# A transformer layer with experts: the largest expert's slots last, its readings split, one-hots over all partitions

## Chip, core and metric

The kernel runs on one core of one Trainium2 chip. The metric is the device time of the program in microseconds. Times in the trace count from the first instruction of the profiled execution. TensorE is PE, VectorE DVE, ScalarE ACT, GpSimd POOL, and SyncE SP; SP does nothing but start DMAs and wait.

## What is computed

16 sequences of 128 tokens with 256 channels: an embedding with a layer norm, one attention layer, and a layer of eight experts of which each token takes the best two. Cut to what matters here:

```python
emb = W_word[src] + W_pos[:seq_len][None, :, :] + W_seg[seg]
out = (emb - mu) * rsqrt(var + LN_EPS) * gamma + beta
...
scores = xf @ W_gate + b_gate
topk_val, topk_idx = jax.lax.top_k(scores, TOP_K)                # 2 of 8
onehot = jax.nn.one_hot(topk_idx, N_EXPERTS)
w = jnp.einsum('nk,nke->ne', topk_val, onehot)
h = relu(jnp.einsum('nd,edh->neh', xf, W1) + b1)
y = jnp.einsum('neh,ehd->ned', h, W2) + b2
out = jnp.einsum('ned,ne->nd', y, w)                             # and the residual
```

The kernel does not compute all experts for all tokens. It sorts tokens by expert and computes only what was chosen.

## The kernel before

**Tiles.** A tile is one sequence, 128 tokens on 128 partitions; two tiles are a pair, and there are eight pairs. All engines run a loop over pairs in which each does a different stage of several pairs (embedding, attention, projection, routing). The order within an engine is the order in which the code is written, and semaphores tie the engines together.

**Start.** The segment rows of the first three pairs don't come by gathers. SP loads the segment ids (`seg_ids`) and the table of 3 rows (`seg_table`) onto 3 partitions, DVE compares the ids with the partition's number (`seg_one_hot`, L1005), and TensorE multiplies one-hots and table (`segment_rows`, L674) on top of the position rows (L673). DVE adds the product to the gathered words (L1030). SP's DMAs go out in the order in which they are written: token ids, position rows, `seg_ids`, `seg_table`, and more behind them.

**Routing.** For each pair, `route` finds the two best experts and `seen` and `chosen`, counts of tokens per expert. TensorE's `before` (L590, L592) turns them into the number of earlier tokens of the same expert; DVE's `places` (L1204 to L1211) makes `dest` of them, the row of each token in `x_rows` in HBM, where each expert has its own region. POOL scatters the rows (L441), four DMAs for a pair. W1 and W2 are cut into a high and a low part for the products; ACT makes the high parts (`high_weights`) and DVE the low ones (`low_weights`, L1011), W1's in four pieces in the last four turns of the loop in which there is routing, ahead of `places`.

**Table.** After the last pair, DVE works out how many tiles of 128 rows each expert has, and from that the list of slots. A slot is one tile of one expert. There are 39 in the program (16 x 2 + 7), experts in ascending order, and behind them spare slots on padding rows. `slot_row` says where a slot's rows lie, `slot_col` where its weights lie; engines read them into registers (SP in L341, PE and DVE in L72). `ring_wait` (L1296) says how many slots of each of four buffers must have been sent before all slots of experts 0 to 6, and before all slots, are in HBM. Then come W2's low parts and the gates in the order of the visits (`swapped`, `gates`).

**Slots.** SP loads a slot into one of four buffers (L344), at first four, then each when its buffer is free (`next_slot`: slot transposed, `to_row` worked out). PE transposes (L752), ACT and DVE make high and low parts (L817, L1314), PE multiplies by W1 (L488 to L490), DVE adds the bias (L1335) and works out `to_row` (L1338), the row in `y_rows` of each token. The row depends on whether the slot's expert is the lower one of the token's two (first visit) or the higher one (second visit): `slot_x[.., D+1]` holds the lower one's number and is compared with `slot_e`. Then a second product, the second bias (L1355), and POOL sends the result (L470).

**Tail.** SP reads `ring_wait` into eight registers (L367), waits for the slots of experts 0 to 6 (L372), and reads the first visits back in four DMAs of 512 KB (L378); it waits for all slots and reads the second visits in eight DMAs of 256 KB (L381). DVE mixes them into `h` with 2 x 16 operations (L1362) once its slot loop is over, and ACT writes `out` in eight DMAs (L985).

## Time and profile before

| what | us |
|---|---|
| median of three timed runs | 274.25 (273.88 to 275.31) |
| profiled execution, its own time | 270.21 |
| span of the profiled execution | 268.4 |
| from DVE's last addition in the slots to the end | 19.85 |
| PE busy | 235.2 (88%) |
| DVE busy | 212.0 (79%) |
| ACT busy | 129.0 (48%) |
| POOL busy | 125.6 (47%) |

The span runs from the first instruction to the last. A busy share is a mean over stages: PE is full in the slots and idle in the tail. So the stages are read one by one: what is it that ends last, and what waits for it.

### The profile page before, as it was taken

How to read it: one execution, taken by the hardware profiler on the slowest of the kernel's cores; microseconds unless marked ns; L12 is line 12 of the kernel's file. 1: busy time of each engine (PE TensorE's matmuls, PEld its weight loads, DVE VectorE, ACT ScalarE, POOL GpSimd, SP SyncE). 2: the span in 40 equal slices, each digit the busy share in tenths (PEclk: the TensorE clock that was granted, in tenths of full speed). 3: DMA queues.
4: the chain of work that ended last, by engine and by line, in shares of the span. 5: the costliest groups of instructions: out<-in, count | busy, mean ns of one | idle time of the engine just before them, and what ended most of it. 6: DMA issues, size and time to landing. Idle time of an engine off the chain costs nothing.

```text
span 268.4 us, 6012 instructions
## 1 busy us (share of the span) xinstructions
PE 235.2 (88%) x1474; PEld 159.4 (59%) x1482; DVE 212.0 (79%) x719; ACT 129.0 (48%) x263; POOL 125.6 (47%) x125
## 2 busy tenths in 40 slices
PE   7979979999999999999799899699999999999000
PEld 3433526464656465755456444499999999998000
DVE  2597768988999999959736779588788888888594
ACT  1022686888787968877663300234343333442000
POOL 4355565565668761606062573025445454545200
PEclk9999999999999999999999999999999999999855
DMA  6547555636943320201020237244445545541998
GB/s 202 189 155 197 167 105 141 163 75 182 313 77 98 46 75 4 79 0 60 22 79 7 74 115 201 79 118 110 131 126 151 130 111 124 156 130 45 281 364 302
DMA packets 28505, 34.79 MB, mean 130 GB/s; under 512 B 3828, under 2 KB 25977, under 8 KB 28220
## 3 DMA queue, kind: packets, MB, share of 16 engines
q1 hardware_dynamic: 17900, 18.83, 24.7%
q0 software_dynamic: 6576, 11.84, 16.6%
q10 hardware_dynamic: 4000, 3.77, 4.2%
q8 instruction: 14, 0.23, 0.4%
q14 instruction: 15, 0.12, 0.2%
HBM read 21.92 MB, written 13.42 MB: 132 GB/s over the span
## 4 chain that ended last, share of the span: by engine, by line
PE 37%; issue 26%; POOL 18%; DMA 8%; DVE 5%; ACT 3%; SPq 1%; DVEq 0%; POOLq 0%
POOL x_rows L441 10%; PE ps L488 6%; PE ps L489 6%; PE ps L490 6%; POOL h L387 5%; PE ps L664 4%; DMA qst<-x_rows 3%; POOL rstd L414 3%; PE ps L752 3%; DVE h L1362 3%; DMA prob<-y_rows 2%; PE ps L773 2%; PE ps L542 2%; PE ps L559 2%; DMA x_rows<-rows,dest 2%
## 5 line engine op out<-in xcount | busy, mean ns | idle before, releaser
L470 POOL DMA_INDIRECT y_rows<-yd,to_row x39 | 38.4, 984 | 48.2 <-DVE yd L1355 46.9
L441 POOL DMA_INDIRECT x_rows<-rows,dest x32 | 31.5, 983 | 32.2 <-DVE dest L1211 24.4
L830 ACT ACTIVATE prob<-ps,rn 128x512 f32<-128x512 f32 x64 | 38.7, 687 | 8.9 <-remote 8.2
L817 ACT ACTIVATE xT_hi<-ps 128x256 fp32r<-128x256 f32 x39 | 15.0, 385 | 40.9 <-PE ps L752 40.9
L681 PE MATMUL ps<-blank 128*128 128x512 f32 x64 | 32.5, 644 | 1.4 <-DVE blank L993 1.4
L488 PE MATMUL ps<-w_hi,xT_hi 128*128 x78 | 25.4, 326 | 0.6 <-ACT xT_hi L817 0.6
L488 PE MATMUL ps<-w_hi,yT_hi 128*128 x78 | 25.1, 322 | 0.1
L965 ACT ACTIVATE yT_hi<-ps 128x256 fp32r<-128x256 f32 x39 | 15.0, 386 | 21.1 <-PE ps L773 20.6
L1314 DVE TENSOR_TENSOR xT_lo<-ps,xT_hi 128x256 fp32r<-128x256 f32 x39 | 16.6, 425 | 10.7 <-ACT xT_hi L817 10.0
L414 POOL TENSOR_TENSOR rstd<-var_e,half 128x2 f32<-128x2 f32 x16 | 12.2, 764 | 27.3 <-DVE var_e L1022 27.2
L387 POOL DMA_INDIRECT h<-w_word,widx x16 | 21.9, 1369 | 6.6 <-issue 3.7
L664 PE MATMUL ps<-wq,xT 128*128 128x384 f32 x64 | 22.0, 487 | 0.8 <-ACT xT L817 0.8
L489 PE MATMUL ps<-w_lo,xT_hi 128*128 x78 | 22.0, 282 | 0.0
L490 PE MATMUL ps<-w_hi,xT_lo 128*128 x78 | 22.0, 282 | 0.0
L490 PE MATMUL ps<-w_hi,yT_lo 128*128 x78 | 22.0, 281 | 0.0
L489 PE MATMUL ps<-w_lo,yT_hi 128*128 x78 | 21.9, 281 | 0.0
L681 PEld LDWEIGHTS ps<-blank 128*128 128x128 f32 x64 | 12.2, 205 | 13.2 <-issue 11.5
L1017 DVE BATCH_NORM_STATS2 bn<-h 128x6 f32<-128x256 f32 x48 | 18.0, 417 | 0.4
L542 PE MATMUL ps<-qT,kT 32*128 32x512 f32 x128 | 18.3, 640 | 0.0
L1346 DVE SCALAR_TENSOR_TENSOR yT_lo<-ps,yT_hi 128x256 fp32r<-128x256 f32 x39 | 16.6, 424 | 1.4
L387 POOL DMA_INDIRECT h<-w_seg,sidx x10 | 16.3, 1626 | 3.0 <-issue 1.8
L752 PE MATMUL ps<-cf,qst 128*128 128x128 f32 x78 | 15.4, 279 | 2.3 <-DMA qst<-x_rows 2.2
(139 smaller groups left out, 559.9 us busy)
## 6 DMA issues: line engine op xcount, KB each, us to landing
qst<-x_rows SPq DMA_DIRECT2D x39, 129.0 KB, 2.4
w_lo<-w SPq DMA_DIRECT2D x4, 1024.0 KB, 5.7
biases<-b SPq DMA_DIRECT2D x2, 1024.0 KB, 7.2
prob<-y_rows SPq DMA_DIRECT2D x4, 512.0 KB, 5.7
later<-y_rows SPq DMA_DIRECT2D x8, 256.0 KB, 7.1
out<-h ACTq DMA_DIRECT2D x8, 256.0 KB, 3.1
h<-w_pos SPq DMA_DIRECT2D x2, 512.0 KB, 3.6
x_rows<-pad_rows SPq DMA_DIRECT2D x1, 903.0 KB, 13.7
```

What stands on the lines that cost most here:

```text
L387: nc.gpsimd.indirect_dma_start(out=h[:, t, :], out_offset=None, in_=table, in_offset=bass.IndirectOffsetOnAxis(ap=idx[:, t:t + 1], axis=0) ...
L414: nc.gpsimd.tensor_tensor(out_ap, in_ap, half[:, 0:2], ALU.pow).then_inc(done, 1)
L441: nc.gpsimd.indirect_dma_start(out=x_rows, out_offset=bass.IndirectOffsetOnAxis(ap=dest[:, t, k:k + 1], axis=0), in_=rows[:, t % (2 * RBUF ...
L470: nc.gpsimd.indirect_dma_start(out=y_rows, out_offset=bass.IndirectOffsetOnAxis(ap=to_row[:, t:t + 1], axis=0), in_=slot_y[:, n, :], in_of ...
L488: nc.tensor.matmul(out_ap, ah, bh, start=k == 0, stop=False)
L489: nc.tensor.matmul(out_ap, ah, bl, start=False, stop=False)
L490: last = nc.tensor.matmul(out_ap, al, bh, start=False, stop=k == n - 1)
L542: nc.tensor.matmul(bank(S_BANK + g), kT[r, a, :], qT[r, a, :], start=True, stop=False)
L664: last = nc.tensor.matmul(ps[:, QKV_BANK + a, 0:QKV], xT[:, k, a, :], wq[:, k, :], start=(k == 0), stop=(k == KC - 1))
L681: nc.tensor.matmul(bank(ZERO_BANK), blank[:, 0:P], blank[:], start=True, stop=True)
L752: last = nc.tensor.transpose(ps[:, SX + b, k * P:(k + 1) * P], slot_x[:, n, k * P:(k + 1) * P], ident)
L830: nc.scalar.activation(prob[:, a, g, :], bank(S_BANK + g), ACT.Exp, scale=rn[:, p % 2, c:c + 1]).then_inc(probs_ready[a], 1)
```

## The change

Four edits.

1. **Segments.** `seg_ids`, `seg_one_hot` and `seg_table` lie on 128 partitions instead of 3. The ids are loaded to all of them, the table is cleared by DVE and then filled in its 3 rows, and the products have 128 rows of which 3 count.
2. **Largest expert last.** At pair 5 (`COUNTED`) TensorE also writes the number of tokens that each expert has in the first five pairs. DVE finds the expert with the most (`last_expert`). The table leaves it out of the ascending order and puts its slots behind all others. A first visit is now one to the expert whose turn comes first. `bounds` (slots of all but the last expert, and of all) takes the place of two entries of `ends`. The comparison in `to_row` needs one more step: ACT squares a difference for each slot (`codes`), and DVE compares the square with `code_0`. ACT's loop over slots is written out. The swaps for the gates have three more operations.
3. **Readings.** SP reads `ring_wait` into its registers between the first four slot loads and the loop over the others. Of the four readings of first visits, the last two also wait until DVE has finished all 39 slots.
4. **Low parts.** The last two of W1's four low parts come after `places` (and after `last_expert`) instead of ahead of it.

```diff
+COUNTED = 5
...
-        seg_ids, seg_one_hot = prob_f[0:SEGS, 0:early].bitcast(I32), prob_f[0:SEGS, early:2 * early]
-        seg_table, pos_rows = y[0:SEGS, 0, :], h[:, SEQS - 1, :]
+        seg_ids, seg_one_hot = prob_f[:, 0:early].bitcast(I32), prob_f[:, early:2 * early]
+        seg_table, pos_rows = y[:, 0, :], h[:, SEQS - 1, :]
...
-            sp.dma_start(seg_ids, seg_rows.partition_broadcast(SEGS)).then_inc(seg_rows_in, 16)
-            sp.dma_start(seg_table, w_seg).then_inc(seg_rows_in, 16)
+            sp.dma_start(seg_ids, seg_rows.partition_broadcast(P)).then_inc(seg_rows_in, 16)
+            sp.wait_ge(blank_ready, 2)
+            sp.dma_start(seg_table[0:SEGS, :], w_seg).then_inc(seg_rows_in, 16)
...
             for s in range(XBUF):
                 load_slot(first_rows[s], s)
+            sp.wait_ge(ring_steps, RING_STEPS)
+            sent = [sp.value_load(ring_wait[0:1, c:c + 1], min_val=16, max_val=16 * RINGS) for c in range(2 * YBUF)]
...
-            sp.wait_ge(ring_steps, RING_STEPS)
-            sent = [sp.value_load(ring_wait[0:1, c:c + 1], min_val=16, max_val=16 * RINGS) for c in range(2 * YBUF)]
-
...
             for c in range(VISIT_DMAS):
+                if c == VISIT_DMAS // 2:
+                    sp.wait_ge(slot_out_ready, SLOTS)
...
+                if p == COUNTED:
+                    last = nc.tensor.matmul(ps[:, PLACE_BANK, 2 * EXPERTS:3 * EXPERTS], cb[:, B_ONES:B_ONES + P], seen[:, 0, :],
+                                            start=True, stop=True)
...
+            def codes(s):
+
+                nc.scalar.activation(code[:, s:s + 1], slot_x[:, s % XBUF, D + 1:D + 2], ACT.Square,
+                                     bias=code_by[:, s:s + 1]).then_inc(code_ready, 1)
+
...
+            V.memset(seg_table, 0.0).then_inc(blank_ready, 1)
...
+                if p == COUNTED:
+                    V.tensor_copy(cnt_0[:], ps[:, PLACE_BANK, 2 * EXPERTS:3 * EXPERTS]).then_inc(last_steps, 1)
+                    dve.wait_ge(last_steps, 1)
...
-                if 0 <= i - 7 < PIECES:
-                    low_weights(w1_f, i - 7, i - 6)
+                if PAIRS - 1 <= i <= PAIRS:
+                    low_weights(w1_f, i - PAIRS + 1, i - PAIRS + 2)
...
+                if i - 4 == COUNTED:
+                    last_expert()
+                if PAIRS < i <= PAIRS + 2:
+                    low_weights(w1_f, i - PAIRS + 1, i - PAIRS + 2)
...
+            V.tensor_tensor(tiles[:], all_tiles[:], not_last[:], ALU.mult).then_inc(table_steps, 1)
+            V.tensor_reduce(bounds[:, 1:2], all_tiles[:], AX_X, ALU.add).then_inc(table_steps, 1)
...
-                    V.scalar_tensor_tensor(to_row[:, n:n + 1], slot_x[:, m % XBUF, D + 1:D + 2], slot_e[:, m:m + 1],
+                    dve.wait_ge(code_ready, m + 1)
+                    V.scalar_tensor_tensor(to_row[:, n:n + 1], code[:, m:m + 1], code_0[:, m:m + 1],
```

Where the instructions stand. DVE, routing of pairs 5 and 6, rows of before from the count of pair 6 to the routing of pair 7 (`seen` is the count, `w_lo` the low part, `sco` the first operation of the next routing):

```order
L1199 TENSOR_TENSOR seen<-seen,chosen 128x8
L1011 TENSOR_TENSOR w_lo<-w_lo,w_hi 128x1024
L1204 TENSOR_TENSOR place<-ps,cf 128x16
L1207 TENSOR_TENSOR picked<-pick,place 128x32
L1209 TENSOR_REDUCE destf<-picked 128x4
L1211 CAST dest<-destf 128x4
L1172 TENSOR_TENSOR sco<-ps,bg 128x16
```

The same place on DVE in the changed kernel:

```order
L1227 TENSOR_TENSOR seen<-seen,chosen 128x8
L1235 TENSOR_TENSOR place<-ps,cf 128x16
L1238 TENSOR_TENSOR picked<-pick,place 128x32
L1240 TENSOR_REDUCE destf<-picked 128x4
L1242 CAST dest<-destf 128x4
L1039 TENSOR_TENSOR w_lo<-w_lo,w_hi 128x1024
L1200 TENSOR_TENSOR sco<-ps,bg 128x16
```

The low part has moved from ahead of the four operations of the places to behind them.

SP, before, from the last slot load to the readings; `qst` is the slot buffer, `prob` and `later` take the visits (two of the eight register loads are shown):

```order
L344 DMA qst<-x_rows 128x258
L367 TENSOR_LOAD ring_wait
L367 ISA x2
L367 TENSOR_LOAD ring_wait
L367 ISA x2
```

SP in the changed kernel, from the load of slot 3 to the loop over the other slots (the last two of the eight register loads are shown):

```order
L364 DMA qst<-x_rows 128x258
L379 TENSOR_LOAD ring_wait
L379 ISA x2
...
L379 TENSOR_LOAD ring_wait
L379 ISA x2
L381 UNCONDITIONAL_BRANCH
L381 ISA
L361 TENSOR_LOAD slot_row
L361 ISA x2
L368 REGISTER_ALU
L364 ISA
L364 DMA qst<-x_rows 128x258
```

The eight register loads stand between slot 3 and the load of slot 4 now, where before the loop followed at once.

## Rows read from the trace of the kernel before

**Rows 1.** The page's TensorE clock in 40 slices, tenths of full speed.

```profile
PEclk9999999999999999999999999999999999999855
```

**Rows 2.** Stretch at the start: length, busy PE, PEld, DVE, ACT, POOL, clock, DMA, GB/s.

```profile
3.00:6.00 3.00, 3.00 (x5) 1.16 (x4) 0.00 (x0) 0.00 (x0) 2.08 (x2) 1.00 1.01 331
```

**Rows 3.** Timeline of DVE at the start: start, us, instruction, idle before.

```profile
6.48 0.84 DVE L1005 TENSOR_SCALAR prob<-prob,cf 3x768 f32<-3x768 int32 x1 [4.07 <-DMA y<-w_seg]
10.15 0.69 DVE L1030 TENSOR_TENSOR h<-h,ps 128x512 f32<-128x512 f32 x1 [2.83 <-PE ps L674]
```

**Rows 4.** Timeline of DVE, routing of pairs 6 and 7.

```profile
152.00 1.23 DVE L1011 TENSOR_TENSOR w_lo<-w_lo,w_hi 128x1024 fp32r<-128x1024 f32 x1
153.14 0.17 DVE L1204 TENSOR_TENSOR place<-ps,cf 128x16 f32<-128x16 f32 x1
...
153.80 0.17 DVE L1211 CAST dest<-destf 128x4 int32<-128x4 f32 x1
155.53 0.18 DVE L1172 TENSOR_TENSOR sco<-ps,bg 128x16 f32<-128x16 f32 x1 [1.56 <-PE ps L576]
...
158.26 0.17 DVE L1211 CAST dest<-destf 128x4 int32<-128x4 f32 x1
```

**Rows 5.** Timeline of POOL: first scatters of pair 6 and of pair 7.

```profile
154.25 0.96 POOL L441 DMA_INDIRECT x_rows<-rows,dest  x1 [1.63 <-DVE dest L1211]
...
159.31 1.01 POOL L441 DMA_INDIRECT x_rows<-rows,dest  x1 [0.30 <-issue]
```

**Rows 6.** Timeline of TensorE: second product of the count of pair 6.

```profile
152.18 0.17 PE L592 MATMUL ps<-seen,cb 128*128 128x16 bf16 x1
```

**Rows 7.** Timeline of DVE: end of the table, of the swaps, first slot.

```profile
161.82 0.18 DVE L1282 TENSOR_SCALAR slot_r<-slot_e 128x39 f32<-128x39 f32 x1
162.03 0.20 DVE L1284 SCALAR_TENSOR_TENSOR slot_row<-slot,slot_r 128x39 int32<-128x39 f32 x1
162.15 0.18 DVE L1286 TENSOR_SCALAR slot_col<-slot_e 128x39 int32<-128x39 f32 x1
...
169.02 0.19 DVE L1311 TENSOR_REDUCE gates<-swap_a 128x16 f32<-128x32 f32 x1
171.00 0.97 DVE L1314 TENSOR_TENSOR xT_lo<-ps,xT_hi 128x256 fp32r<-128x256 f32 x2 [1.78 <-ACT xT_hi L817]
```

**Rows 8.** Chain of work that ended last, start of the slots: start, us, what.

```profile
163.16 4.52 DMA x_rows<-rows,dest
...
167.91 0.36 SPq L344
...
173.55 0.33 SPq L344
...
175.34 2.78 DMA qst<-x_rows
...
178.16 0.44 PE ps L752 x2
```

**Rows 9.** Register loads by line: duration ns min/median/max, first and last start.

```profile
L72 DVEq TENSOR_LOAD <-slot_col x1: 995/995/995, 169.0 to 169.0; - x1
...
L367 SPq TENSOR_LOAD <-ring_wait x8: 264/266/625, 238.7 to 243.0; - x8
```

**Rows 10.** Timeline of SP: readings of the first visits.

```profile
247.67 2.09 SPq L378 DMA_DIRECT2D prob<-y_rows  x4
```

**Rows 11.** Timeline of DVE: last addition of the slots, and the mixes.

```profile
248.13 0.42 DVE L1355 TENSOR_TENSOR yd<-ps,biases 128x256 f32<-128x256 f32 x1 [0.50 <-PE ps L490]
251.51 3.25 DVE L1362 SCALAR_TENSOR_TENSOR h<-prob,gates,h 128x256 f32<-128x256 f32 x8 [2.96 <-DMA prob<-y_rows]
```

**Rows 12.** Stretches of the slots and of the tail, columns as in rows 2.

```profile
220.00:240.00 20.00, 20.00 (x167) 19.47 (x166) 17.22 (x53) 7.98 (x21) 10.12 (x11) 1.00 0.53 136
240.00:248.00 8.00, 7.85 (x63) 7.23 (x61) 6.51 (x19) 2.43 (x7) 4.54 (x5) 1.00 0.18 69
...
256.00:260.00 4.00, 0.00 (x0) 0.00 (x0) 4.00 (x11) 0.00 (x0) 0.00 (x0) 0.50 1.10 365
```

More of the change, by code:

```diff
@@ L172, in attention_moe_program @@
         ends = sb("ends", [P, EXPERTS])
+        big = sb("big", [P, EXPERTS])
+        cnt_0 = sb("cnt_0", [P, EXPERTS])
+        not_last = sb("not_last", [P, EXPERTS])
+        all_tiles = sb("all_tiles", [P, EXPERTS])
+        spare_0 = sb("spare_0", [P, 1])
+        big_i = sb("big_i", [P, EXPERTS], U32)
+        last_e = sb("last_e", [P, 1])
+        last_8 = sb("last_8", [P, 1])
+        bounds = sb("bounds", [P, 2])
+        tiles_l = sb("tiles_l", [P, 1])
+        spare = sb("spare", [P, SLOTS])
+        spare_by = sb("spare_by", [P, 1])
+        code_by = sb("code_by", [P, SLOTS])
+        code_0 = sb("code_0", [P, SLOTS])
+        code = sb("code", [P, SLOTS])
+        turn_of = sb("turn_of", [P, SEQS, TOPK])
         slot_e = sb("slot_e", [P, SLOTS])
@@ L1004, in _ @@
             dve.wait_ge(table_in, 16)
-            V.tensor_scalar(seg_one_hot, seg_ids, cf[0:SEGS, C_ROW:C_ROW + 1], None, ALU.is_equal).then_inc(seg_picked, 1)
+            V.tensor_scalar(seg_one_hot, seg_ids, cf[:, C_ROW:C_ROW + 1], None, ALU.is_equal).then_inc(seg_picked, 1)
             def low_weights(parts, c, high):
@@ L1262, in _ @@
             dve.wait_ge(table_steps, 1)
-            V.tensor_reduce(tiles[:], over[:], AX_X, ALU.add).then_inc(table_steps, 1)
+            V.tensor_reduce(all_tiles[:], over[:], AX_X, ALU.add).then_inc(table_steps, 1)
+            dve.wait_ge(table_steps, 2)
+            dve.wait_ge(last_steps, LAST_STEPS)
+            V.tensor_tensor(tiles[:], all_tiles[:], not_last[:], ALU.mult).then_inc(table_steps, 1)
+            V.tensor_reduce(bounds[:, 1:2], all_tiles[:], AX_X, ALU.add).then_inc(table_steps, 1)
@@ L1278, in _ @@
+            V.tensor_tensor(tiles_l[:], bounds[:, 0:1], bounds[:, 1:2], ALU.subtract).then_inc(table_steps, 1)
+            dve.wait_ge(table_steps, 11)
             V.tensor_reduce(slot_0[:], past_n[:], AX_X, ALU.add).then_inc(table_steps, 1)
-            dve.wait_ge(table_steps, 8)
+            V.scalar_tensor_tensor(slot_e[:], past[:, :, EXPERTS - 1], last_8[:], slot_e[:], ALU.mult,
+                                   ALU.add).then_inc(table_steps, 1)
+            dve.wait_ge(table_steps, 14)
@@ new lines, in _ @@
+            dve.wait_ge(table_steps, 16)
+            V.scalar_tensor_tensor(slot_r[:], slot_0[:], float(P), slot_r[:], ALU.mult, ALU.add).then_inc(table_steps, 1)
+            dve.wait_ge(table_steps, 19)
+            V.scalar_tensor_tensor(slot_row[:], spare[:], spare_by[:], slot_r[:], ALU.mult,
+                                   ALU.add).then_inc(table_steps, 1)
+            V.tensor_scalar(code_by[:], slot_e[:], last_e[:], -0.5, ALU.add, ALU.mult).then_inc(code_steps, 1)
+            V.tensor_scalar(code_0[:], slot_e[:], last_e[:], 0.5, ALU.subtract, ALU.mult).then_inc(code_steps, 1)
```

75 lines of the change are left out of this document (49 added, 26 removed).

## Prediction, made before the changed kernel had run

> **What bounds the kernel now.** The times come first: the median of three timed runs is 274.25 us, the profiled execution took 270.21 us with a span of 268.4 us. All sums below are differences of the span, and the difference is put on the median. Nothing on the page says why the profiled execution is 4.04 us shorter than the median; a rival below takes that up. The clock row of the page shows TensorE at its upper level, 2.4 GHz, until the expert products end [rows 1].
>
> Read by stages, four things set the end in turn. First the start: DVE builds the segment one-hots only when the little table has landed, and the embedding of pair 0 waits for the products made with them; the attention stages hang on that [rows 2, 3]. Second the end of the routing: POOL writes the rows of the last two pairs, one scatter every 1.28 us without a gap, and the last one lands 4.52 us after its start; then SP loads the first slots [rows 5, 8]. Third the slots: the transposes of slot 5 start when its load has landed, at 178.16, and from there TensorE is full (20.00 of 20 us in a stretch, [rows 12]). Fourth the tail, from DVE's last addition at 248.55 to the end at 268.4, 19.85 us: the two halves of the results are read back (4 MB), mixed in by DVE (32 operations), and written out (2 MB) [rows 10 to 12].
>
> **The start: seg_ids over 128 partitions.** Before, the load of seg_ids brings 9 KB, and the table behind it is there when the one-hots start, at 6.48 [rows 3]. Now the same load brings 384 KB, 0.384 MB more ahead of the table in SP's queue. The DMA engines are full just then: share 1.01 at 331 GB/s [rows 2]. If all of the added bytes go ahead of the table, it is later by 0.384 MB / 331 GB/s = 1.16 us. Lower bound 0 (the table overtakes them); upper bound 2.3 us, if SP's queue has only half of the engines while ScalarE's weight loads are in flight. I take 1.1, as the full engines are what the row shows. The one-hot operation stays at 0.84 us, since a partition still holds 768 elements. The added clearing of the table and SP's wait for it lie ahead of this, in the 4.07 us in which DVE waits. Nothing later hides the delay: the residual addition of pair 0 starts when the products are there, 2.83 us after the one-hots [rows 3].
>
> The Trainium skill, "DMA: Bandwidth & Descriptors", section "Queues, rings and completion order", says that a DMA engine takes turns between the queues that have work for it. By that rule the upper bound would hold while the weight loads last, and the sum would be 1.2 us higher. No row here separates the two.
>
> **Routing end: the last low parts later.** At pair 6 DVE cuts the low part of W1 (1.23 us) and then works out the places; dest is complete at 153.97, and POOL starts 0.28 us later [rows 4, 5]. Now the places come first and wait only for the count, whose last product ends at 152.35 [rows 6]. From 153.14 to 153.97 the four operations took 0.83; started at about 152.4 they end at 153.2, and POOL starts at 153.5 instead of 154.25. Its four scatters of pair 7 would follow at 158.6, but their own dest, complete at 158.43 as before, lets them go at 158.7 instead of 159.31: 0.6 us gained. The moved part ends at about 154.4, under DVE's wait of 1.56 us ahead of the routing of pair 7 [rows 4]. At pair 5 the same move, the copy of the count and the six small operations that find the largest expert, about 1.4 us by the prices below, are bounded by 0 and 0.3 us: DVE waits for TensorE behind them. I take 0. W1's low parts are needed only by the first slot, 15 us later.
>
> **Tables, codes and swaps on DVE.** The table has 8 operations more, the codes 4, the swaps 3. From start to start a dependent small operation costs 0.21 us and an independent one 0.12 [rows 7]. In the table three lengthen the chain and five are packed beside others; I count 0.7 us until slot_col is there (162.33 before), so the first row numbers are in SP's registers under the last scatter's landing, as before. Codes 0.7 and swaps 0.6: in all 2.0 us. DVE finished at 169.21, had its registers at about 170.3 after a load of 0.995 [rows 7, 9] and waited for the first slot until 171.00. Now it is ready at 172.3, 1.3 us after that.
>
> **Eight register loads ahead of the slot loop.** SP's eight loads of ring_wait ran from 238.7 to 243.0, where nothing waited for SP: 0.61 us each, 4.9 us in all [rows 9]. Now they stand between slot 3 and slot 4. SP issues the first four loads 0.6 us earlier, from 167.3 to about 169.3 (0.36 us each and the gaps), then reads registers until 174.2. The row number of slot 4, which used to be read under a wait, costs about 1.1, so slot 4 is issued at 175.3 instead of 173.55, and slot 5 1.79 us later, as before, at 177.1 instead of 175.34. With the 2.78 us of its landing TensorE gets it at 179.9 instead of 178.16: 1.7 us late [rows 8]. DVE's lateness alone would give some 1.0 to 1.3 (TensorE waited 0.3 for this load); the two don't add. Bounds for the slots' shift: 0.9 (DVE alone, and a shorter landing) and 2.3 (a landing of 3.4). Since TensorE is full behind it, nothing of it is caught up. The 37 one-column squares on ScalarE are hidden: it is busy 7.98 of 20 us [rows 12]. They are bounded by 0 and 0.2 us on the whole.
>
> **The tail: half of the first readings early.** Evaluating the reference on its inputs gives tiles of 3, 1, 16, 1, 1, 11, 3, 1 for the experts: 37 slots, two spare. Before, expert 7 is last with one tile, so the first readings wait for the 36th slot's sending and are issued at 247.67 [rows 10]. Now expert 2 is last with 16, and the other 21 are long sent when SP leaves its loop. Two of the four readings (1 MB) pass during the last slots, where the DMA engines are 0.18 busy; the other two are issued when the last slot is done. DVE no longer waits 2.96 us [rows 11]: eight mixes take 3.25 us, the third reading lands about 3.8 us after its issue, and the mixes end 2.9 us earlier against the end of the slots. But the engines are full in the tail (share 1.10, 365 GB/s) [rows 12]. The bytes left are 1.05 MB fewer, 2.9 us, and start 0.9 us later against the slots' end (248.55 instead of 247.67): a gain of 2.0. I take 2.5, between the two.
>
> **Sum.** +1.1 (start) + 1.7 (slots, with the 0.6 of the routing in it) - 2.5 (tail) = +0.3 us: 268.7 of span, and 274.25 + 0.3 = 274.5 on the median. With the bounds: low 0 + 0.9 - 2.9 = -2.0, high 2.3 + 2.3 + 0.5 (count and squares) - 2.0 = +3.1, so 272.2 to 277.4.
>
> **Rivals.** (1) *The clock at the start.* The timed runs are 4.04 us longer than the profiled one. If in them TensorE falls to 1.2 GHz around the products of 3 rows, which use little of the array, full products could keep it at 2.4 GHz: 274.5 - 4.0 = 270.5. For it: the 4.04 us, which no row explains. Against it: the clock row shows the full level right there. The Trainium skill, "TensorE: Matmul & The Clock Gate", section "Part 1: The HAM clock gate", ties the clock to how busy TensorE has been. By that rule products of 3 rows without gaps keep it up as well as full ones, and the widening brings nothing; the clock row agrees. (2) *The early costs are hidden.* The table isn't held up (0) and slot 4 is late by DVE alone (+0.9): 0 + 0.9 - 2.9 = -2.0, 272.2. For it speak the bounds of the terms; against it, that two covers must hold at once. (3) *The register loads are dearer, and the kernel is slower.* The load of DVE's first registers took 0.995 us [rows 9], not 0.61. If SP's eight take 0.9 each in their new place, slot 4 is 2.3 us later still, and the time is 276.8. From 0.75 us per load on, the kernel is slower by over 0.5%. Against it: the pitch of 0.61 is of the same engine and the same eight loads.
>
> **Chances.** The forecast, with 272.9 to 275.6 as its own range: 0.47. Rival 1: 0.22. Rival 2: 0.11. Rival 3, with the half-speed queue of the start as a second way there: 0.20. A measurement of this kernel can tell about 0.5% (1.4 us) from no change. Faster by more than that: rivals 1 and 2, 0.33; within: 0.47; slower: 0.20. The range takes in most of rival 1 and the lower part of rival 3: 270.7 to 276.3.
>
> **What the profile after would show.** Start: the one-hots begin at 7.6 (6.5 if hidden, 8.8 at half speed). Routing: the last scatter starts 0.6 us earlier against that, at about 163.7. SP: eight register loads between the fourth and the fifth slot load, and the transposes of slot 5 about 2.8 us later than before, at 181.0. Tail: two readings issued during the slots, mixes directly behind the last addition, and 17.4 us from there to the end. I am wrong if the slots start earlier than before, if the clock was the matter, or if the early readings hold up the last slot loads.

## The result, and the profile after

| | median of its executions | shortest to longest | profiled execution | its span | its mean clock |
|---|---|---|---|---|---|
| before, beside the changed kernel | 274.44 us (14) | 269.68 to 275.98 | 270.21 us | 268.4 us | 0.970 |
| changed | 274.56 us (14) | 272.86 to 276.01 | 273.31 us | 271.4 us | 0.953 |

The predicted time was 274.5 us and the median is 274.56. The forecast of no change is wrong all the same: the ratio to before is 1.0091, with a 95% interval of 1.0052 to 1.0130, slower by more than the 0.5% that bounds "no change". Both numbers have to be understood together: the kernel before has executions of about 270.5 us and others of 272 to 276.5, the ratio leaves out those that are over 1.5% above its shortest (5 of before's 14 are left, and all of the changed kernel's), and the medians leave out none. The changed kernel has no short execution among its 14, and its median is that of the kernel before. Why is the subject of what follows.

The clock row of the changed kernel against [rows 1], in slices of 6.8 us:

```profile
PEclk9977999999999999999999999979999999999855
```

There are two falls that the execution of [rows 1] doesn't have, in slices 3 and 4 (from about 15 to 24 us) and at the first expert slots. The stretches behind the segment products (columns as in [rows 2]):

```profile
15.00:18.00 3.00, 0.00 (x0) 0.00 (x0) 2.73 (x11) 0.56 (x2) 2.02 (x3) 0.86 0.83 286
18.00:21.00 3.00, 1.64 (x5) 1.22 (x6) 2.71 (x10) 1.13 (x3) 1.28 (x2) 0.50 0.17 46
21.00:24.00 3.00, 3.00 (x6) 1.53 (x5) 1.17 (x5) 0.00 (x0) 2.18 (x2) 0.50 0.81 258
```

TensorE does nothing from 15 to 18 us and is then granted half, 1.2 GHz, for six microseconds. Its timeline shows why it is idle: the last blank product starts at 13.54 and the next work, the transposes of pair 0's normalised rows (L519), waits 4.03 us for ScalarE's `xn`. The projection (L689) then takes 4.55 us.

```profile
13.54 1.02 PE L706 MATMUL ps<-blank 128*128 128x512 f32 x2
18.59 1.12 PE L519 MATMUL ps<-cf,xn 128*128 128x128 f32 x4 [4.03 <-ACT xn L871]
20.48 4.55 PE L689 MATMUL ps<-wq,xT 128*128 128x384 f32 x8 [0.78 <-ACT xT L842]
```

VectorE at the start, to be laid beside [rows 3], and ScalarE's square of pair 0, the first work behind the projection:

```profile
7.51 0.62 DVE L1033 TENSOR_SCALAR prob<-prob,cf 128x768 f32<-128x768 int32 x1 [4.82 <-DMA y<-w_seg]
11.42 0.69 DVE L1058 TENSOR_TENSOR h<-h,ps 128x512 f32<-128x512 f32 x1 [3.29 <-DMA h<-w_word,widx]
```
```profile
25.07 0.70 ACT L894 ACTIVATE sq<-ps 128x640 f32<-128x640 f32 x1 [4.74 <-PE ps L689]
```

The square stood at 21.61 in the execution of [rows 1 to 3]. Of these +3.46 us, 1.27 are the later residual addition (11.42 against 10.15) and 2.19 the slow transposes and projection. From there to the routing the difference stays.

The row of the addition also says what it waited for: the gathered words (`h<-w_word,widx`), and not the products, for which it waited in [rows 3]. These are the last products of pair 0, before and changed:

```profile
8.69 0.70 PE L673 MATMUL ps<-h,cf 128*128 128x256 f32 x2
9.32 0.69 PE L674 MATMUL ps<-y,prob 3*128 3x256 f32 x2
```
```profile
9.22 0.59 PE L698 MATMUL ps<-h,cf 128*128 128x256 f32 x2
9.65 0.59 PE L699 MATMUL ps<-y,prob 128*128 128x256 f32 x2
```

They end at 10.01 and at 10.24. Before, the addition starts 0.14 us behind that, in the changed kernel 1.18 us. From the start of one pair of instructions to that of the next it is 0.62 us before and 0.43 us in the changed kernel.

The routing, VectorE first and POOL below it, against [rows 4] and [rows 5]:

```profile
156.49 0.17 DVE L1242 CAST dest<-destf 128x4 int32<-128x4 f32 x1
156.57 1.22 DVE L1039 TENSOR_TENSOR w_lo<-w_lo,w_hi 128x1024 fp32r<-128x1024 f32 x1
```
```profile
156.93 1.69 POOL L462 DMA_INDIRECT x_rows<-rows,dest  x1 [0.88 <-DVE dest L1242]
...
166.51 0.99 POOL L462 DMA_INDIRECT x_rows<-rows,dest  x1 [0.30 <-issue]
```

`dest` is ready earlier against its surroundings, but the scatter that it releases takes 1.69 us instead of 0.96, with the low part of W1 beside it.

The start of the slots, VectorE and TensorE (the second row is the transposes of slot 5):

```profile
175.47 0.76 DVE L1389 TENSOR_TENSOR xT_lo<-ps,xT_hi 128x256 fp32r<-128x256 f32 x2 [0.87 <-ACT xT_hi L842]
```
```profile
183.56 0.38 PE L777 MATMUL ps<-cf,qst 128*128 128x128 f32 x2
```

And SyncE's register loads, which now stand behind the load of slot 3; the load of slot 4 follows at 179.00:

```profile
L379 SPq TENSOR_LOAD <-ring_wait x8: 261/266/278, 173.1 to 177.4; - x8
```

The tail, against [rows 11]:

```profile
253.42 0.42 DVE L1431 TENSOR_TENSOR yd<-ps,biases 128x256 f32<-128x256 f32 x1 [0.49 <-PE ps L511]
253.76 3.24 DVE L1438 SCALAR_TENSOR_TENSOR h<-prob,gates,h 128x256 f32<-128x256 f32 x8
258.40 3.25 DVE L1438 SCALAR_TENSOR_TENSOR h<-prob,gates,h 128x256 f32<-128x256 f32 x8 [1.40 <-DMA prob<-y_rows]
```

The mixes no longer wait 2.96 us behind the last addition, though the third reading now costs 1.40. From the end of the slots to the end of the span it is 17.55 us, against 19.85.

Five marks cut the span into stages that can be compared between kernels: the square of pair 0 (S), the start of the last scatter (R), the transposes of slot 5 (T), the end of VectorE's last slot addition (E), and the end. In us:

| profiled execution | S | S to R | R to T | T to E | E to end | span |
|---|---|---|---|---|---|---|
| before, the one of [rows 1] | 21.61 | 141.55 | 15.00 | 70.39 | 19.85 | 268.4 |
| changed | 25.07 | 141.44 | 17.05 | 70.29 | 17.55 | 271.4 |
| difference | +3.46 | -0.11 | +2.05 | -0.10 | -2.30 | +3.0 |

### The profile page after: what moved, and what is told of

It is laid out like the page before. It is cut to its first block, busy times and chain, and to the rows that moved or that the text cites. A ratio compares the mean times of both kernels' runs of the same rounds, so it can differ in the third digit from the quotient of the medians.

```text
span 271.4 us, 5967 instructions
## 1 busy us (share of the span) xinstructions
PE 237.8 (88%) x1483; PEld 163.3 (60%) x1483; DVE 219.1 (81%) x743; ACT 136.1 (50%) x302; POOL 127.6 (47%) x125
## 4 chain that ended last, share of the span: by engine, by line
issue 34%; PE 27%; POOL 23%; DVE 9%; DMA 3%; DVEq 1%; ACT 0%; POOLq 0%; SPq 0%
POOL h L408 10%; POOL x_rows L462 7%; PE ps L509 7%; PE ps L511 6%; PE ps L510 6%; POOL rstd L435 6%; PE ps L777 3%; PE ps L798 3%; DVE h L1438 2%; DMA prob<-y_rows 2%; DMA qst<-x_rows 1%; DVE w_lo L1039 1%; PE ps L706 1%; ACT xn L871 0%; DVEq L74 0%
## 5 line engine op out<-in xcount | busy, mean ns | idle before, releaser
L462 POOL DMA_INDIRECT x_rows<-rows,dest x32 | 32.6, 1020 | 30.9 <-DVE dest L1242 23.1
L689 PE MATMUL ps<-wq,xT 128*128 128x384 f32 x64 | 23.8, 518 | 0.8 <-ACT xT L842 0.8
L1410 DVE TENSOR_TENSOR y<-ps,biases 128x256 f32<-128x256 f32 x39 | 16.5, 424 | 3.1 <-PE ps L511 2.4
L689 PEld LDWEIGHTS ps<-wq,xT 128*128 128x128 f32 x64 | 12.5, 205 | 8.5 <-issue 1.5
```

What stands on the lines that cost most here:

```text
L462: nc.gpsimd.indirect_dma_start(out=x_rows, out_offset=bass.IndirectOffsetOnAxis(ap=dest[:, t, k:k + 1], axis=0), in_=rows[:, t % (2 * RBUF ...
L689: last = nc.tensor.matmul(ps[:, QKV_BANK + a, 0:QKV], xT[:, k, a, :], wq[:, k, :], start=(k == 0), stop=(k == KC - 1))
```

## The experiments

**First the kernel before once more, and edit 1 by itself.** What stands below as "beside" is the kernel before, run again in turn with the experiments of a group on the same chip: 273.38 us median for the first four (270.49 to 276.44), 274.50 for the next four (269.75 to 276.45), 273.31 for the last four (271.83 to 277.24). The kernel before as its own experiment gives the scale of what is no difference. Its medians in these rounds lie up to 1.8 us apart (273.31 to 275.07), so a difference between medians of two groups of less than that says little.

> The kernel before, unchanged, to see the clock of each of its runs. Its timed runs lie at 272.4 to 276.0 us with two at 269.7 and 270.7; its profile was one of the short ones (270.2 us, mean clock 0.970). Theory A (in most runs TensorE falls to 1.2 GHz somewhere before the slots, and the first profile was an exception): most runs at 273 to 276 us with a mean clock of 0.94 to 0.955, and this profile, if it is one of those, shows a stretch at 0.5 ahead of 30 us or around the first slots. Theory B (the difference is not TensorE's clock): long runs with a mean clock of 0.97.

275.07 us median, ratio 0.9998 (0.9938 to 1.0057). Its profile fell on a long execution (275.87 us, span 274.0), and that is what made it useful: it shows what a kernel before is like that takes 275 us instead of 270. The clock row, then two stretches of TensorE alone (length, busy time, clock, DMA share, GB/s), its timeline, and ScalarE's square:

```profile
PEclk9957999999999999999999999779999999999755
```
```profile
12.00:15.00 3.00, 3.00 (x10) 0.87 0.76 256
15.00:18.00 3.00, 3.00 (x5) 0.50 0.30 66
```
```profile
13.46 0.69 PE L674 MATMUL ps<-y,prob 3*128 3x256 f32 x2
14.09 1.10 PE L673 MATMUL ps<-h,cf 128*128 128x256 f32 x2
15.12 1.22 PE L674 MATMUL ps<-y,prob 3*128 3x256 f32 x2
```
```profile
25.06 0.70 ACT L869 ACTIVATE sq<-ps 128x640 f32<-128x640 f32 x1 [5.24 <-PE ps L664]
```

The clock falls among the products of 3 and of 128 rows, at about 14.6 us, though TensorE is busy without a gap; it comes back at about 24.3. A second fall lies at the first slots. The marks are S 25.06, R 166.60 (141.54 behind S), T 17.48 behind R, E 70.26 behind T, and 19.7 of tail. So the long execution of before differs from the short one by 3.45 us in the start and 2.48 us from R to T, which is its whole 5.6 us (within 0.3). Its start ends at the same moment as that of the changed kernel, 25.06 against 25.07.

How common is each? Of the 79 executions beside the twelve experiments, 15 had a mean clock of 0.968 or more and took 269.75 to 270.88 us: 7 of 29 in the first group, 8 of 27 in the second, none of 23 in the third. So ratios of different groups can't be laid beside each other: those of the second group stand about a per cent above what the medians say, and those of the third are taken against a kernel before without short executions. Of the changed kernel's 14 none was above 0.956 or under 272.86 us. As the kernel before can show none in 23, the count alone doesn't prove that the short ones are lost; the traces have to say why.

Then everything but edit 1:

```diff
-        seg_ids, seg_one_hot = prob_f[:, 0:early].bitcast(I32), prob_f[:, early:2 * early]
+        seg_ids, seg_one_hot = prob_f[0:SEGS, 0:early].bitcast(I32), prob_f[0:SEGS, early:2 * early]
...
-            sp.wait_ge(blank_ready, 2)
-            sp.dma_start(seg_table[0:SEGS, :], w_seg).then_inc(seg_rows_in, 16)
+            sp.dma_start(seg_table, w_seg).then_inc(seg_rows_in, 16)
```

> The changed kernel with the segment ids, one-hots and table on 3 partitions again, all else as changed. Theory A (the wide products end sooner, TensorE then idles 4.0 us and its clock falls at the first projection): a profile without the stretch at half clock near 18 to 24 us, first residual addition at about 10.2 instead of 11.4, projection of pair 0 2.2 us quicker; 3.4 us shorter than the changed kernel in a run where the clock stays up, about 270 us. Theory B (only the DMA bytes cost): 1.1 us shorter, 273.4 us, and the clock falls all the same.

274.97 us, ratio 1.0057 (1.0001 to 1.0114). Neither theory's time came out (about 270, 273.4), and no execution was under 271.86 us or above a mean clock of 0.961: taking edit 1 back doesn't by itself bring the short executions back. On the medians edits 2 to 4 alone bring nothing. Its profile is of the long kind, with the fall among the products of 3 rows again (0.90 at 12 to 15 us, 0.50 from 15 to 24), the square at 25.14. So it doesn't test what the idle time behind wide products costs; the fifth experiment does.

And edit 1 alone, the same lines the other way round in the kernel before:

> The kernel before with the segments on 128 partitions and nothing else. Theory A: the products take 0.43 us instead of 0.62 each, TensorE idles 4 us ahead of the first transposes, the clock reads 0.5 at 18 to 24 us, and the attention starts 3.5 us later than in the first profile of before: 273.7 us and hardly any run under 272. Theory B: 1.1 us above before's median, 275.5 us, whatever the clock does.

275.43 us, ratio 1.0116 (1.0059 to 1.0173), and no execution under 274.77. TensorE's stretches (columns as in the last group of them):

```profile
12.00:15.00 3.00, 2.47 (x10) 1.00 0.67 220
15.00:18.00 3.00, 0.00 (x0) 1.00 0.78 261
18.00:21.00 3.00, 1.72 (x5) 0.58 0.16 44
21.00:24.00 3.00, 3.00 (x6) 0.50 0.87 265
```

The two stretches at 12 to 18 us now have the full clock, as the full products held it, but they are done early, TensorE is idle, and the clock falls at 18 instead of at 14.6. The square is at 25.69. The widening moved the fall and didn't remove it. The median is the second theory's number (275.5), the trace is the first theory's; the time alone would have named the wrong one.

The fourth of this group puts SyncE's eight register loads back behind its slot loop:

```diff
-            sp.wait_ge(ring_steps, RING_STEPS)
-            sent = [sp.value_load(ring_wait[0:1, c:c + 1], ...) for c in range(2 * YBUF)]
             whole = SLOTS - SLOTS % XBUF
...
+            sp.wait_ge(ring_steps, RING_STEPS)
+            sent = [sp.value_load(ring_wait[0:1, c:c + 1], ...) for c in range(2 * YBUF)]
             def wait_for_slots(k):
```

> The changed kernel with the eight register loads of ring_wait back behind the loop over slots. The readings stay split and early. Theory A (the loads hold up slots 4 and 5): slot 4 is issued under a wait again, the transposes of slot 5 come 0.7 us earlier (only DVE's lateness of 1.3 us is left), 273.8 us. Theory B (DVE's lateness alone sets the slots' shift): no difference, 274.5 us. In both the two early readings go out at about 5 us before the end of the slots.

274.27 us, ratio 1.0093 (1.0052 to 1.0133). R is at 166.88 and T at 184.04, 17.16 behind it, as in the changed kernel (17.05). The chain of its slots' start runs over VectorE: the gates end at 174.98, a register load of 0.82, then `xT_lo` at 175.85. Taken alone, the register loads cost nothing that shows.

**Filling TensorE's idle time.** If the idle time behind the wide products lets the clock fall, blank products in it must bring it back, although they add 3.5 us of work.

```diff
             for p in range(FIRST):
                 segment_rows(p)
-            zeros(1)
+            zeros(5)
```

> The changed kernel with five blank products of 128x512 behind the segment products in place of one: 3.5 us more of work for TensorE in the 4.03 us in which it stood idle (14.5 to 18.6). Theory (the widening only moves the fall of the clock: TensorE ends the wide products early, stands idle, and is granted 0.50 from 18 to 24 us): the clock row shows no 5 in the first slices, the first square of the layer norm behind pair 0's projection comes at about 22.9 instead of 25.07, and the median is about 272.3, 2.2 us under the changed kernel's 274.5. Rival (the start is held by the late table alone, the clock costs nothing there): the square stays at 25.0 and the median at 274.5. Second rival (the four added products are late themselves and hold up the first transposes): the first transpose moves past 18.6, and the time is 275 or more.

271.92 us, 270.88 to 273.56, ratio 1.0044 (1.0008 to 1.0080): 2.6 us under the changed kernel's 274.56, and no execution of the long kind. The clock row, a stretch, the projection and the square:

```profile
PEclk9999999999999999999999999989999999999955
```
```profile
18.00:21.00 3.00, 1.95 (x8) 1.00 0.17 52
```
```profile
14.27 4.46 PE L706 MATMUL ps<-blank 128*128 128x512 f32 x10
18.99 0.66 PE L519 MATMUL ps<-cf,xn 128*128 128x128 f32 x4 [0.27 <-ACT xn L871]
20.43 2.82 PE L689 MATMUL ps<-wq,xT 128*128 128x384 f32 x8 [0.78 <-ACT xT L842]
```
```profile
23.28 0.70 ACT L894 ACTIVATE sq<-ps 128x640 f32<-128x640 f32 x1 [3.00 <-PE ps L689]
```

The eight projection products take 2.82 us instead of 4.55, the transposes 0.66 instead of 1.12: 2.2 us for the clock. The square came 1.8 us earlier and not 2.2, as the residual addition of this execution stood at 11.82 instead of 11.42, again behind the gathered words.

> The kernel before with the segment one-hots and table over 128 partitions and five blank products behind them: edit 1 alone, with its idle time filled. Against the wide one-hots alone (275.43 us) it shows what the clock of the start is worth: theory 2.2 us or more, 273.2, with the one-hots still at 7.5 and the square of pair 0 at about 22.9. Against the changed kernel with the same five blank products it shows what the other edits (largest expert last, early readings, later low parts) bring: theory, between -1 and +1 us, since 2.3 us of the tail are paid back by VectorE being 1.24 us late at the first slot, a stretched scatter and the register loads. Rival (the other edits gain their 2.3 us): this kernel is 2 us slower than the changed kernel with the five products.

This is the same pair of edits on the kernel before:

```diff
-        seg_ids, seg_one_hot = prob_f[0:SEGS, 0:early].bitcast(I32), prob_f[0:SEGS, early:2 * early]
+        seg_ids, seg_one_hot = prob_f[:, 0:early].bitcast(I32), prob_f[:, early:2 * early]
...
-            zeros(1)
+            zeros(5)
```

271.82 us, 270.24 to 273.34, ratio 1.0022 (0.9983 to 1.0060). Two things follow. Against the wide one-hots alone (275.43, on another chip) the filled idle time is worth 3.6 us by the medians. That is more than the start's 2.2: in the two profiles R to T also went from 17.60 to 16.30, which the blank products don't explain. And against the kernel above (271.92), which has edits 2 to 4 besides, the difference is 0.1 us: with the start's clock taken out of the comparison those three edits bring nothing that the medians show. They do shorten the tail (19.5 here, 17.7 there), and something is paid elsewhere: from R to T it is 16.30 here and 17.16 there. The square is 0.9 us earlier here, as the addition stood at 10.92 and not at 11.82, behind the gathered words in both; that is no cost of the three edits. Without it the two profiles would leave them a gain of about 1 us, so how much of the tail's gain is paid back is known only roughly.

**Where the 2.3 us of the tail are paid.** First the gates, whose ten small operations stand on VectorE ahead of the first slot; here they go into the slot loop, one behind every second slot from slot 6 on:

```diff
+                if s >= 6 and s % 2 == 0 and (s - 6) // 2 <= SWAP_STEPS:
+                    swap_step((s - 6) // 2)
```

> The changed kernel with the ten operations that work out the gates (turn_of to gates) taken from ahead of the first slot and put into the slot loop, one behind every second slot from slot 6 on. Theory (VectorE's lateness at the first slot sets the slots' start): the low half of slot 0 starts 2 us or more earlier, at about 173.3 (as soon as the slot's rows are there) instead of 175.47, TensorE's idle time of 1.77 us ahead of the first product of a slot is gone, the clock stays up at the first slots, and the transposes of slot 5 start 0.5 to 2 us earlier; median 273.0. Rival (the slot loads behind SyncE's register loads set it): the transposes of slot 5 stay within 0.4 us of 183.56 against the first slot load, and the median is 274.3 to 275.5, since the operations then cost VectorE about 3 us inside the loop, where it is busy 55 of 60 us.

273.92 us, 272.33 to 275.30, ratio 1.0100 (1.0057 to 1.0143). `xT_lo` starts 7.99 us behind R instead of 8.96, a microsecond earlier as it should, and T is 17.04 behind R, not moved at all. TensorE's timeline names what is late next:

```profile
182.94 0.44 PE L777 MATMUL ps<-cf,qst 128*128 128x128 f32 x2 [0.99 <-DMA qst<-x_rows]
```

These are the transposes of slot 4, waiting for a load that SyncE issued late, behind its register loads. The rival was right on T; the median of 273.92 lies between its 274.3 and the theory's 273.0. That the register loads (fourth experiment) and VectorE's lateness (this one) each hide the other is what the ninth experiment tests.

Next the order of the low parts of W1, put back to that of before:

```diff
-                if PAIRS - 1 <= i <= PAIRS:
-                    low_weights(w1_f, i - PAIRS + 1, i - PAIRS + 2)
+                if 0 <= i - 7 < PIECES:
+                    low_weights(w1_f, i - 7, i - 6)
...
-                if PAIRS < i <= PAIRS + 2:
-                    low_weights(w1_f, i - PAIRS + 1, i - PAIRS + 2)
```

> The changed kernel with all four low parts of W1 where they stood before, ahead of the places of their pair: edit 4 undone. Theory (the later low part runs beside the first scatter of pair 6 and stretches it from 0.96 to 1.69 us, which eats the gain of the earlier places): that scatter takes about 1.0 us and starts 0.7 us later, and the last scatter starts within 0.2 us of where it does in the changed kernel; median within 0.3 us of it. Rival A (the prediction's: the later low part gains 0.6 us): the last scatter 0.6 us later, median +0.6. Rival B (the later low part costs): the last scatter and the median 0.3 to 0.6 us earlier.

POOL's timeline: the last scatter of pair 5, the first of pair 6, and the last of all.

```profile
155.54 0.97 POOL L462 DMA_INDIRECT x_rows<-rows,dest  x1 [0.30 <-ACT rows L921]
158.13 0.96 POOL L462 DMA_INDIRECT x_rows<-rows,dest  x1 [1.63 <-DVE dest L1242]
...
166.97 0.98 POOL L462 DMA_INDIRECT x_rows<-rows,dest  x1 [0.30 <-issue]
```

The scatter takes 0.96 again and starts 2.59 us behind the one ahead of it. In the kernel with five blank products, which has the later low parts, it starts 1.85 us behind and takes 1.69. From that last scatter of pair 5 to the last of all it is 11.43 here and 11.44 there: the 0.74 us gained and the 0.73 us lost cancel to a hundredth. The theory held on the scatters. The median, 275.05 us (274.13 to 276.64; ratio 1.0148, 1.0091 to 1.0205), is 0.5 above the changed kernel's, where 0.3 at most was expected; the two weren't run side by side, and I read nothing into it.

In the changed kernel a scatter which starts 0.36 us into an operation of VectorE on 128x1024 elements, both inputs in SBUF, ends 0.83 us after that operation does. The kernel before with the wide table and the blank products shows it a second time, at another place, beside the first of W2's low parts (163.81):

```profile
163.92 1.95 POOL L442 DMA_INDIRECT x_rows<-rows,dest  x1 [0.30 <-issue]
```

The other order shows no such wait. In the kernel before, the last scatter of pair 5 starts 0.36 us ahead of a low part (152.00, [rows 4]); it takes 0.97, and the low part takes its usual 1.23:

```profile
151.64 0.97 POOL L441 DMA_INDIRECT x_rows<-rows,dest  x1 [0.30 <-ACT rows L896]
```

By the Trainium skill, "SBUF — State Buffer", section "Who interferes with whom", a VectorE instruction with two SBUF inputs contends with a GpSimd instruction that reads SBUF, and the shared pair of ports is an exclusive lock. The trace agrees where the scatter comes second: 0.83 us behind the end of VectorE's operation is nearly a scatter's whole 0.96. Where VectorE comes second, it isn't held up here. By that rule the 0.6 us of routing gain had no place in the sum.

**Both covers at once, and everything together.** The ninth kernel is the seventh and the fourth in one, gates in the loop and register loads behind it.

> The changed kernel with both covers of the slots' start taken away at once: the gate operations inside the slot loop and SyncE's eight register loads behind its loop. Each alone left the transposes of slot 5 where they were, 17.0 us after the start of the last scatter (17.05 changed kernel, 17.04 gates late, where slot 4 then waited 0.99 us for its load). Theory (two costs of about 1 us lie beside each other, each the cover of the other): together they bring it to 15.0 to 16.0, and the median to about 273.0 against 274.5 of the changed kernel. Rival (TensorE's clock at 0.5 from 175 to 181 us sets the slots' start, as in the profiles of the kernel before with 17.5): it stays at 17.0 and the median at 274.

274.07 us, ratio 1.0003 (0.9962 to 1.0043). From R to T it is 16.47 us (167.68 to 184.15) against 17.05, and no transpose waits for a load behind the second slot. The direction is the theory's, the size is not: 15 to 16 and a median of 273 were expected, and 274 is the number of the rival, TensorE's clock at the slots. The rest of R to T is the first slot's load, which landed later against R in this execution (7.5 us instead of 6.76), and the clock: 0.66 at 175 to 180 us. With the fall of the start still in, the median shows next to nothing of it.

The tenth kernel adds the five blank products and takes the last low part of W1 away from the scatter:

```diff
-            zeros(1)
+            zeros(5)
...
-                if PAIRS < i <= PAIRS + 2:
+                if i == PAIRS + 1:
                     low_weights(w1_f, i - PAIRS + 1, i - PAIRS + 2)
...
+            low_weights(w1_f, PIECES - 1, PIECES)
             for c in range(PIECES):
                 low_weights(w2_f, c, PIECES + c + 1)
```

> The kernel above with five blank products behind the segment products and with the last low part of W1 moved from beside the first scatter of pair 6 to ahead of W2's low parts. Theory: the pair 6 scatter takes 0.96 again and the last scatter starts 11.4 - 0.7 = 10.7 us after the last scatter of pair 5; layer norm square of pair 0 at about 23; the tail 17.5 us. From the 271.9 us of the changed kernel with five blank products: -0.7 (scatters) and -1.3 (slots' start) = 269.9, below the best executions of the kernel before (269.75 to 270.6) in the median. Rival (VectorE is late again, since the moved low part takes 1.2 us right before the first slots): 270.6 to 271.3.

270.81 us, 269.72 to 271.33, ratio 0.9887 (0.9834 to 0.9940): faster than the kernel before in this group, which had no short execution there, and level with its short executions elsewhere (269.75 to 270.88). The clock row, and POOL's first scatter of pair 6:

```profile
PEclk9999999999999999999999999999999999999955
```
```profile
154.54 0.96 POOL L463 DMA_INDIRECT x_rows<-rows,dest  x1 [0.88 <-DVE dest L1243]
```

The scatter is short and early at once, and the last one starts 11.22 us behind the last of pair 5 instead of 11.44. Only 0.2 of the 0.7 us arrives: POOL now runs into the `dest` of pair 7 (0.46 us) and another scatter takes 1.27. R to T is 15.85, E to end 17.7. The median is 0.9 above the expected 269.9 and within the rival's 270.6 to 271.3; and VectorE is as late as in the changed kernel, as the rival has it: `xT_lo` starts 8.96 us behind R.

The eleventh also fills the idle time at the first slots:

```diff
-            zeros(12)
+            zeros(14)
...
+                if s == -1:
+                    nc.tensor.matmul(bank(SY + 1), blank[:, 0:P], blank[:], start=True, stop=True)
                 if 0 <= s + 1 < SLOTS:
                     up(s + 1, (s + 1) % 2, column(s + 1))
```

> The kernel above with blank products where TensorE stands idle around the first slots: fourteen in place of twelve ahead of the first slot, and one between the transposes and the first product. Theory (the clock at 0.5 to 0.75 in the five microseconds from about 175 costs about 1 us): no digit under 9 in the clock row at the first slots and about 269.0. Rival (TensorE waits there for loads and VectorE anyway, the lower clock is hidden, or the added products are late themselves): within 0.4 us of the kernel above, or 0.5 slower.

269.58 us, 268.65 to 270.94, ratio 0.9841 (0.9785 to 0.9898). It is the best of all, 1.6% under the kernel before by the ratio and 1.4% by the medians, and its median lies 0.1 us under the shortest execution on record of that kernel (269.68). Over the tenth kernel its gain of 1.2 us is likely but not shown: the intervals overlap, and the tenth's own profile has the full clock at the slots too, with R to T at 15.85 there and 15.74 here.

The last experiment asks whether the widening is needed at all. It keeps the 3 rows and puts full blank products between them:

```diff
             for p in range(FIRST):
                 segment_rows(p)
-            zeros(1)
+                zeros(1)
```

> The kernel before, three rows as it was, with one blank product of 128x512 behind the segment products of each of the first three pairs (two more than before, 1.7 us). In typical executions of the kernel before the clock falls at 14.6 us, during those products. Theory (full products among them keep it up): no fall at the start, square of pair 0 at about 22.0 to 22.5 instead of 25.06, and a median of about 271.5, with no start delay of a wide table. Rival (the products of three rows let the clock fall whatever stands between them): it falls at 14 to 18 us in the profile and the median is 274 or more.

271.55 us, 270.25 to 273.60, ratio 0.9927 (0.9892 to 0.9961). TensorE's stretches keep the full clock through the products of 3 rows and beyond, and the square stands where it stood in the short execution of before:

```profile
12.00:15.00 3.00, 3.00 (x10) 1.00 0.81 261
15.00:18.00 3.00, 2.88 (x10) 1.00 0.33 95
```
```profile
21.51 0.70 ACT L869 ACTIVATE sq<-ps 128x640 f32<-128x640 f32 x1 [3.00 <-PE ps L664]
```

This one line does as much as edit 1 in its best form (271.82 us in the sixth experiment), without the later table. The 1.7 us of added products cost nothing: the transposes start 7.16 us behind the residual addition, as before (7.17), so `xn` sets them. The addition, at 10.06, waits for the gathered words here too, though the one-hots started at 5.71.

## Why the prediction was wrong, point by point

**The start** is the term that failed: +3.46 us against the kept-clock execution of before, and not +1.1. The prediction asked what the later table delays, and never what TensorE does between the last product and `xn`. "The one-hot operation stays at 0.84 us" was not right, it takes 0.62, and the wide products follow each other at 0.43 us instead of 0.62, so the products end at 14.5 instead of about 16.1 although they begin later. TensorE then waits 4.03 us, the clock falls, and the transposes and the projection cost 2.2 us more. The fifth experiment shows it: with the idle time filled the 2.2 us are back.

The other 1.27 us look like the predicted 1.1, but that is luck. "The residual addition of pair 0 starts when the products are there" no longer holds: the products of pair 0 end only 0.23 us later, and the addition waits 1.04 us more for the gathered words. Why they land later isn't tested; the load of 384 KB beside them is the obvious candidate. Nor is the table's delay measured well by one pair of traces. The one-hots start at 7.51, predicted 7.6, but over all traces they start at 5.71 to 6.48 with 3 rows (four) and at 7.04 to 8.36 with 128 (ten), 1.75 us apart in the mean; the 8.8 of a queue at half speed stands in none.

**The first rival** had half of the mechanism. Its reason, that timed executions of before lose the clock around the products of 3 rows, is borne out by the second look at the kernel before, at 14.6 us, and its "against" (that [rows 1] shows the full level right there) rested on a single execution of the short kind. Its conclusion, 270.5, took for granted that full products are enough. They keep the clock while they last. By the Trainium skill, "TensorE: Matmul & The Clock Gate", section "Part 1: The HAM clock gate", the clock follows how busy TensorE has been, and the prediction read from it that products without gaps keep it up at 3 rows as well. Here the trace of the long execution disagrees, with 3.00 of 3 us busy as the clock falls. What it says of idle time the changed kernel bears out.

**The size on the median** came out as 274.56 by luck: two differences cancel in it, and the sum had neither. Against a long execution of before the changed kernel is level in the start, and its tail is shorter; against a short one it is 3.0 us longer. With the share of each kind among before's 14 executions the medians come out equal; with another share they would not. The sum had set both on top of each other as if each execution of before were the profiled one plus 4.04 us.

**The routing gain of 0.6** was 0.1. The places are early, as worked out, but the scatter that they release is stretched by 0.73 us beside the low part that was moved behind them. The eighth experiment shows the cancellation.

**VectorE's 2.0 us and the eight register loads.** `xT_lo` is 1.12 us later against the last scatter (8.96 against 7.84), predicted 1.3. The register loads have a pitch of 0.61 us, as before, so the third rival's dearer loads fall; slot 4 is issued at 179.00. The transposes of slot 5 are 2.05 us later against R, where "1.7" was predicted with the routing gain in it, so 2.3 without. But the reading that SyncE's loads set it, with VectorE's lateness under it, is only half the story: the fourth and seventh experiments each took one away and moved nothing, and the ninth took both and moved 0.6 us. The other traces narrow the rest down to TensorE's clock at 175 to 180 us. Where it is 0.50 to 0.55, R to T is 17.48 and 17.60 without edits 2 to 4 (first and third experiment) and 18.09 and 17.90 with them or most of them (second and eighth). Where it is 1.00, R to T is 15.00 before and 15.85 and 15.74 in the tenth and eleventh. So at like clocks the difference is 0.3 to 0.9 us, and more than half of the 2.05 seems to go with the clock, 0.76 in the changed kernel and 1.00 in the execution of [rows 1]; the prediction had no term for it. How much the landing of the first loads adds is open: it differs by up to 1.3 us between executions against the last scatter.

**The tail** was right: 17.55 us, predicted 17.4; the gain is 2.30, predicted 2.5, and the mixes begin directly behind the last addition.

**The signs.** The 0.20 for slower came from dear register loads and a half-speed queue, neither of which happened. What made the kernel slower than before's short executions, the loss of the clock by finishing early, was in no rival.

## What to carry to other kernels

When an edit makes TensorE finish something sooner than its successor can use, ask what the clock does in the gap, and price the work behind the gap at both levels; here 4 us of idle time cost 2.2 us, and 3.5 us of blank products in it won them back without a cost that shows. Check also which input a waiting operation got last: a faster or slower path to one of them moves nothing while another is later. Where the profiled execution is some per cent shorter than the median, take a second profile before building a sum on the first, since it may show a different bound. Two delays that lie side by side must be taken away together, or each experiment shows that its own is free.

## What the runs showed that I had not expected

- Where products of 3 rows and of 128 rows take turns, each pair of matmul instructions starts 0.62 us after the last, the ones of 128 rows too; with 128 rows throughout it is 0.43 us (256 columns, f32, granted clock 1.00 for both). Which of the two sets the slower pace isn't shown, as no run has products of 3 rows alone.
- TensorE can be busy for the whole of a stretch and still lose the clock in it: 3.00 of 3 us busy, granted 0.87 and then 0.50, in the long execution of before, and with the same code in others it stays at 1.00 (12 to 15 us in the execution of [rows 1]). What decides between the two is not settled by any run here. Blank products of 128x512 between them kept it up in the profiled execution, and in 12 executions none had the mean clock of a long one (0.937 in the second look at the kernel before; here 0.953 to 0.970).
- An indirect scatter of POOL takes 0.96 us alone and 1.39, 1.69 or 1.95 us when it starts 0.66, 0.36 or 0.11 us into an operation of VectorE with two SBUF inputs of 128x1024 elements (1.22 us); it ends about 0.83 us behind the operation each time. When the scatter starts first, neither is longer.
